# Seven half rows of weights, keys reloaded in quarters, three buffers in the projection, queries normalised on GpSimd

### Which function is being tuned?

```python
xn = layernorm(x)
# branch 1: 16 heads of 16, attention over all 4096 rows
def yat(x, w, b, alpha):
    dot = x @ w
    dist = sum(x*x, -1) + sum(w*w, 0) - 2*dot
    return (dot*dot / (dist + 1e-5) + b) * (sqrt(256) / log(257)) ** alpha
q, k, v = yat(xn, wq, bq, aq), yat(xn, wk, bk, ak), yat(xn, wv, bv, av)
sq = (q @ k.T) ** 2                              # per head, 4096 x 4096
w = softmax(sq / (|q|^2 + |k|^2 at the query's own row - 2*sq + 1e-5))
out1 = (w @ v) @ wo + bo
# branch 2: two layers over 2 x 2048 rows; 8 heads of 64, windows of 128
for l in range(2):
    q, k, v = split(shift(x) @ wqkv[l])
    q, k = rotary(l2norm(q) * qs, l2norm(k) * ks)
    x = x + softmax(mask(8 * q @ k.T)) @ v @ wo  # own window and the one before
    x = x + (a * gelu(g)) @ w2 + b2              # a, g from layernorm(shift(x)) @ w1 + b1
return x0 + out1 + x
```

### What does the change do?

Seven half rows replace three whole rows of weights; scores run 16 steps ahead and turning 12 behind. The keys are held once and reloaded in four quarters of three transfers each; the three parts are stored once instead of in eight copies, queries are stacked by seven or eight loads. In the projection several buffers become three, the quotient goes from VectorE to GpSimd and the bias with scale from VectorE to ScalarE; norm sums take one wide product. In branch 2 GpSimd multiplies the queries by their inverse norm, so the exponentials need no scale, and the row maxima come out negated. Slots of branch 2 move.

```diff
-Q_PARTS = (0, 0, 1, 1, 0, 2, 1, 2)
-K_PARTS = (0, 1, 0, 1, 2, 0, 2, 1)
+Q_PARTS = (0, 0, 0, 1, 1, 1, 2, 2)
+K_PARTS = (0, 1, 2, 0, 1, 2, 0, 1)
...
-PARTS_STORED = 16 * NB
+PARTS = 3
+PARTS_STORED = 16 * PARTS
...
-            for blk, part in enumerate(part_order[n]):
-                sp.dma_start(dram[n + "stack"][c * HPC:(c + 1) * HPC, blk * DH:(blk + 1) * DH, g * G:(g + 1) * G],
+            for part in range(PARTS):
+                sp.dma_start(dram[n + "stack"][c * HPC:(c + 1) * HPC, part * DH:(part + 1) * DH, g * G:(g + 1) * G],
                              t["parts"][part][:, b, :]).then_inc(s[f"parts{b}_stored"], 16)
...
+    def quotient(k):
+        b = k % 2
+        pool.wait_ge(s["inv"], k + 1)
+        pool.tensor_tensor(dsq[:, k % 3, :], dsq[:, k % 3, :], den[:, b, :], ALU.mult).then_inc(s["y0"], 1)
...
         dve.reciprocal(den[:, b, :], den[:, b, :]).then_inc(s["inv"], 1)
...
-        dve.tensor_tensor(y[:, b, :], dsq[:, b, :], den[:, b, :], ALU.mult).then_inc(s["y0"], 1)
-        dve.wait_ge(s["y0"], k + 1)
-        dve.tensor_scalar(y[:, b, :], y[:, b, :], t["bcol"][n][:, c:c + 1], scale[:, i:i + 1],
-                          ALU.add, ALU.mult).then_inc(s["y"], 1)
...
+    def finish(k):
...
+        act.activation(y[:, b, :], dsq[:, k % 3, :], ACT.Identity, bias=bias, scale=scale).then_inc(s["y"], 1)
+        act.activation(parts[0][:, k % 3, :], dsq[:, k % 3, :], ACT.Identity, bias=bias, scale=scale).then_inc(s["high"], 1)
...
-        for j in range(4):
-            col = (i * 4 + j) * H + c * HPC
-            mm = pe.matmul(ps[7][:, col:col + HPC], t["ysq"][:, k % 2, j * P:(j + 1) * P], t["sel"][:, :],
-                           start=True, stop=True)
-        mm.then_inc(s["norm_ps"], 1)
+        pe.matmul(ps[6][0:H, :], t["sel"][:, (1 - c) * HPC:(1 - c) * HPC + H], t["ysq"][:, k % 2, :],
+                  start=(k % 4 == 0), stop=(k % 4 == 3)).then_inc(s["norm_ps"], 1)
...
-NW = 3
+NW = 7
+KEYS = 2 * G
+K_LOADS = 16 * 3
...
-SCORES = 14
-ROW, TURN, WEIGH = 9, 10, 12
-TAKE_OUT, FOLD = 20, 21
+SCORES = 16
+ROW, TURN, WEIGH = 11, 12, 14
+TAKE_OUT, FOLD = 22, 23
...
-    return {"kst": [sb(f"k_stack{i}", [P, S], BF16) for i in range(2)],
+    return {"kst": sb("k_stack", [P, S], BF16),
...
-            "w": [sb(f"weights{i}", [P, S]) for i in range(NW)],
+            "w": [sb(f"weights{i}", [P, HALF]) for i in range(NW)],
...
+    def load_keys(h, c):
+        cols = slice(c * KEYS, (c + 1) * KEYS)
+        if h:
+            sp.wait_ge(s["filled"], SLOT["S", 8 * (NT * h - 1) + 2 * c + 1] + 1)
...
+        for blk in range(0, NB, 3):
+            rows = min(3, NB - blk) * DH
+            sp.dma_start(t["kst"][blk * DH:blk * DH + rows, cols],
+                         dram["kstack"][h, 0:rows, cols]).then_inc(s[f"k_loaded{c % 2}"], 16)
...
-        sp.dma_start(t["qst"][n % 4][:, :], dram["qstack"][h, :, i * P:(i + 1) * P]).then_inc(s[f"q_loaded{n % 4}"], 16)
+        for blk, part in enumerate(Q_PARTS):
+            sp.dma_start(t["qst"][n % 4][blk * DH:(blk + 1) * DH, :],
+                         dram["qstack"][h, part * DH:(part + 1) * DH,
+                                        i * P:(i + 1) * P]).then_inc(s[f"q_loaded{n % 4}"], 16)
...
-                           ACT.Exp, bias=f["ntop"][:, h:h + 1], scale=f["rinv"][:, h:h + 1],
+                           ACT.Exp, bias=f["ntop"][:, h:h + 1],
...
-            dve.tensor_reduce(f["top"][:, 2 * hp + e:2 * hp + e + 3:2],
+            dve.tensor_reduce(f["ntop"][:, 2 * hp + e:2 * hp + e + 3:2],
                               ps[e][:, :].rearrange("p (c n) -> p c n", c=2)[:, :, cols],
-                              AX.X, ALU.max).then_inc(s["tops"], 1)
-        hs4 = slice(2 * hp, 2 * hp + 4)
-        dve.wait_ge(s["tops"], 4 * i + hp + 2)
-        dve.scalar_tensor_tensor(out=f["ntop"][:, hs4], in0=f["top"][:, hs4], scalar=-1.0,
-                                 in1=f["rinv"][:, hs4], op0=ALU.mult, op1=ALU.mult).then_inc(s["neg_top"], 1)
+                              AX.X, ALU.max, negate=True).then_inc(s["neg_top"], 1)
...
     def rotate_q(i, step):
         if step == 0:
-            pool.wait_ge(s["sq_sums"], i + 1)
+            pool.wait_ge(s["rinv"], RSQRT_OPS * (i + 1))
             pool.wait_ge(s["roped"], i + 1)
+            pool.tensor_tensor(q3, q3, rinv[:, 0:FH].unsqueeze(2).broadcast_to([P, FH, FD]),
+                               ALU.mult).then_inc(s["q_rot"], 1)
```

More of the change, by code:

```diff
@@ L150, in project_tensors @@
          "xsq": sb("x_norms", [P, T]), "sq_junk": sb("sq_junk", [P, 2, D]), "xsq_T": sb("xsq_T", [P, DC, G]),
-         "dd": sb("dist_base", [P, 2, G]), "dsq": sb("dot_sq", [P, 2, G]), "den": sb("dist", [P, 2, G]),
+         "dd": sb("dist_base", [P, 3, G]), "dsq": sb("dot_sq", [P, 3, G]), "den": sb("dist", [P, 2, G]),
          "y": sb("yat", [P, 2, G]), "ysq": sb("yat_sq", [P, 2, G]), "r1": sb("split_rest", [P, 2, G]),
-         "parts": [sb(f"part{i}", [P, 2, G], BF16) for i in range(3)],
+         "parts": [sb(f"part{i}", [P, 3, G], BF16) for i in range(3)],
          "vaug": sb("values", [P, T, H, VW]),
@@ L159, in project_tensors @@
     return t
[L162 to L166, removed]
+PROJECT_SEMS = """weights xn_stored values_stored parts0_stored parts1_stored parts2_stored
+    stats normed power w_sums v_den v_inv den inv nsum
+    w_squares x_norm xT v_sq v_dist v_scaled x_sq dot_sq dist_base y high mid y_sq
+    w_sums_ps x_turned v_dot dot x_sums norm_ps sums_taken sums_turned
+    sel rstd unit v_y0 v_done y0 rest0 low"""
 def sp_project(sp, dram, t, s, xload):
@@ L220, in pool_project, with add_bias @@
     pool.memset(vaug[:, :, :, DH + 1:VW], 0.0)
-    pool.memset(vaug[:, :, :, DH:DH + 1], 1.0).then_inc(s["v_ones"], 1)
+    pool.memset(vaug[:, :, :, DH:DH + 1], 1.0).then_inc(s["sel"], 1)
+    def add_bias(i):
+        b = i % 2
+        if i == 0:
+            pool.wait_ge(s["w_sums"], 4)
+        pool.wait_ge(s["v_scaled"], i + 1)
+        pool.tensor_tensor(vaug[:, i, :, 0:DH], y[:, b, 0:D].rearrange("p (h d) -> p h d", h=H),
+                           t["brow"][:, :].rearrange("p (h d) -> p h d", h=H), ALU.add).then_inc(s["v_done"], 1)
     for i in range(T):
@@ L236, in pool_project @@
[L236 to L242, removed]
-        if k < NBLK:
[L244 to L248, removed]
+        pool.tensor_tensor(y[:, b, 0:D], dsq[:, i % 3, 0:D], den[:, b, 0:D], ALU.mult).then_inc(s["v_y0"], 1)
@@ new lines, in pool_project, with rest @@
+        if i:
+            add_bias(i - 1)
+    add_bias(T - 1)
+    def quotient(k):
+        b = k % 2
+        pool.wait_ge(s["inv"], k + 1)
+        pool.tensor_tensor(dsq[:, k % 3, :], dsq[:, k % 3, :], den[:, b, :], ALU.mult).then_inc(s["y0"], 1)
+    def rest(k):
+        b = k % 2
+        pool.wait_ge(s["y"], k + 1)
+        pool.wait_ge(s["high"], k + 1)
+        if k >= 2:
+            pool.wait_ge(s["low"], k - 1)
+        pool.tensor_tensor(r1[:, b, :], y[:, b, :], parts[0][:, k % 3, :], ALU.subtract).then_inc(s["rest0"], 1)
@@ L250, in pool_project, with low @@
+    def low(k):
+        b = k % 2
+        pool.wait_ge(s["mid"], k + 1)
+        if k >= 3:
+            pool.wait_ge(s[f"parts{k % 3}_stored"], PARTS_STORED * (k // 3))
+        pool.tensor_tensor(parts[2][:, k % 3, :], r1[:, b, :], parts[1][:, k % 3, :], ALU.subtract).then_inc(s["low"], 1)
+    for k in range(NBLK + 2):
+        if k < NBLK:
+            quotient(k)
+        if 1 <= k <= NBLK:
+            rest(k - 1)
+        if k >= 2:
+            low(k - 2)
     unit, nsum, ntmp = (a.rearrange("p t h -> p (t h)") for a in (keep["unit"][:, :, :], t["nsum"][:, :, :], t["ntmp"][:, :, :]))
-    pool.wait_ge(s["norms_kept"], 1)
+    pool.wait_ge(s["nsum"], NG + 1)
@@ L282, in dve_project @@
     dve.wait_ge(s["power"], POWER_OPS)
-    dve.tensor_scalar(brow[:, :], brow[:, :], scale[:, 2:3], None, ALU.mult).then_inc(s["bv_scaled"], 1)
-    dve.wait_ge(s["w_sums"], 1)
-    dve.wait_ge(s["x_norm"], T)
+    dve.tensor_scalar(brow[:, :], brow[:, :], scale[:, 2:3], None, ALU.mult).then_inc(s["w_sums"], 1)
+    for i, n in enumerate("qk"):
+        dve.tensor_scalar(t["bcol"][n][:, :], t["bcol"][n][:, :], scale[:, i:i + 1], None,
+                          ALU.mult).then_inc(s["w_sums"], 1)
     for i in range(T):
         b = i % 2
+        dve.wait_ge(s["v_dist"], i + 1)
+        dve.wait_ge(s["v_dot"], i + 1)
         dve.wait_ge(s["v_sq"], i + 1)
@@ L323, in dve_project @@
         dve.reciprocal(den[:, b, :], den[:, b, :]).then_inc(s["inv"], 1)
-        dve.wait_ge(s["inv"], k + 1)
         if k >= 2:
[L326 to L329, removed]
-        dve.tensor_tensor(y[:, b, :], dsq[:, b, :], den[:, b, :], ALU.mult).then_inc(s["y0"], 1)
-        dve.wait_ge(s["y0"], k + 1)
-        dve.tensor_scalar(y[:, b, :], y[:, b, :], t["bcol"][n][:, c:c + 1], scale[:, i:i + 1],
-                          ALU.add, ALU.mult).then_inc(s["y"], 1)
[L334 to L338, removed]
+            take_sums(k - 2)
```

(144 more changed lines are left out.)

138 lines of the change are left out of this document (65 added, 73 removed).

### Where does the old version spend its time?

One profiled execution on the slowest core, in us unless ns is written; L12 is line 12 of the kernel. 1 busy time (PEld: TensorE's weight loads), 2 busy tenths in 40 slices (PEclk: granted clock), 3 DMA queues, 4 the chain that ended last, 5 costly groups with the idle time before them and its releaser, 6 DMA issues.

```text
span 8435.7 us, 190473 instructions
## 1 busy us (share of the span) xinstructions
PE 7588.8 (90%) x70400; PEld 4898.4 (58%) x70400; DVE 7407.1 (88%) x11015; ACT 6651.4 (79%) x13815; POOL 7174.6 (85%) x6846
## 2 busy tenths in 40 slices
PE   6579999999999999999999999999999999999998
PEld 3245556556556655655655566565555656555555
DVE  7679889988988998898898899889989888988986
ACT  2378888888888888888888888888888888888885
POOL 4388888888888888888888888888888888888885
PEclk7689999999999999999999999999999999999999
DMA  3610000000000000000000000000000000000002
GB/s 84 160 44 7 15 7 15 8 6 16 7 15 7 15 7 6 15 8 15 7 18 24 8 15 8 15 7 7 15 7 15 7 15 7 7 15 7 8 6 86
DMA packets 311172, 160.64 MB, mean 19 GB/s; under 512 B 219534, under 2 KB 305124, under 8 KB 308196
## 3 DMA queue, kind: packets, MB, share of 16 engines
q1 hardware_dynamic: 310244, 148.46, 6.4%
HBM read 85.48 MB, written 62.91 MB: 18 GB/s over the span
## 4 chain that ended last, share of the span: by engine, by line
PE 27%; POOL 22%; DVE 21%; issue 16%; ACT 12%; DMA 0%; SPq 0%; DVEq 0%; POOLq 0%; ACTq 0%
DVE weights L785 9%; PE rotating_ps L645 8%; POOL pair L849 6%; DVE inverse_ps L775 5%; ACT weights_T L716 4%; POOL weights L843 4%; PE second_ps L1173 4%; PE rotating_ps L649 3%; POOL quad L851 3%; PE out_ps L660 3%; PE rotating_ps L631 3%; ACT weights L699 2%; POOL oct L855 2%; DVE f_top L1407 2%; DVE f_ntop L1412 2%
## 5 line engine op out<-in xcount | busy, mean ns | idle before, releaser
L716 ACT ACTIVATE weights_T<-rotating_ps 128x512 f32<-128x512 f32 x4096 | 2511.3, 613 | 1209.0 <-PE rotating_ps L649 1191.1
L699 ACT ACTIVATE weights<-rotating_ps,score_unit 128x512 f32<-128x512 f32 x4096 | 2895.8, 707 | 35.3 <-PE rotating_ps L631 35.3
L849 POOL TENSOR_TENSOR pair<-weights 128x1024 f32<-128x1024 f32 x1024 | 2423.1, 2366 | 485.6 <-issue 315.2
L645 PE MATMUL rotating_ps<-ident,weights 128*128 128x128 f32 x16384 | 2611.0, 282 | 241.1 <-ACT top_row L710 128.8
L645 PEld LDWEIGHTS rotating_ps<-ident,weights 128*128 128x128 f32 x16384 | 1876.4, 145 | 888.4 <-ACT weights_T L716 243.5
L758 DVE RECIPROCAL inverse_ps<-oct 128x256 f32<-128x256 f32 x1024 | 1802.7, 1760 | 386.5 <-POOL oct L855 311.7
L785 DVE CUSTOM_DVE_ANT_1 weights<-weights,inverse_ps,row_top 128x1024 f32<-128x1024 f32 x1536 | 1898.4, 1236 | 14.3 <-issue 0.7
L631 PE MATMUL rotating_ps<-k_stack,q_stack 128*128 128x512 bf16 x4096 | 1586.3, 388 | 217.8 <-ACT weights_T L716 184.5
L843 POOL TENSOR_SCALAR weights<-weights 128x1536 f32<-128x1536 f32 x1024 | 1508.9, 1474 | 94.7 <-ACT weights L699 8.9
L649 PE MATMUL rotating_ps<-top_row,minus_ones 128*128 128x512 bf16 x4096 | 1569.2, 383 | 0.0
L775 DVE TENSOR_TENSOR inverse_ps<-inverse_ps,pair 128x512 f32<-128x512 f32 x2048 | 1427.3, 697 | 125.0 <-DVE row_top L785 2.9
(11 more groups left out here) (215 smaller groups left out, 8030.6 us busy)
## 6 DMA issues: line engine op xcount, KB each, us to landing
scratch_qstack<-part SPq DMA_DIRECT2D x128, 128.0 KB
scratch_kstack<-part SPq DMA_DIRECT2D x128, 128.0 KB
k_stack<-scratch_kstack SPq DMA_DIRECT2D x16, 1024.0 KB, 5.1
q_stack<-scratch_qstack SPq DMA_DIRECT2D x512, 32.0 KB, 1.8
scratch_values<-values SPq DMA_DIRECT2D x16, 512.0 KB, 7.3
head_values<-scratch_values SPq DMA_DIRECT2D x16, 512.0 KB, 6.0
f_rope_in<-in_rope SPq DMA_DIRECT2D x64, 128.0 KB, 2.2
x_tiles<-in_x SPq DMA_DIRECT2D x8, 512.0 KB, 7.5
```

The source lines that it names most:

```text
L645: pe.matmul(out[:, j * P:(j + 1) * P], w[n % NW][:, c * P:(c + 1) * P], const["ident"][:, :], start=(j == 0), stop=False, is_transpose=Tru ...
L699: act.activation(w[n % NW][:, j * G:(j + 1) * G], bank(("S", 8 * n + j))[:, :], ACT.Square, scale=keep["unit"][:, tile, h:h + 1]).then_inc ...
L716: act.activation(pt[m % NPT][:, :], bank(("T", m))[:, :], ACT.Exp).then_inc(s["emptied"], 1)
L849: pool.tensor_tensor(pair[:, :], d[:, 0:Q2], d[:, Q2:HALF], ALU.mult).then_inc(s["pairs"], 1)
```

### What were the times without the change?

| what | before |
|---|---|
| time, median of 3 runs | 8434.32 us (8431.64 to 8434.32) |
| the profiled execution's own time | 8437.41 us |
| span of its trace | 8435.7 us |
| busy share PE, DVE, POOL, ACT | 90%, 88%, 85%, 79% |
| query and key blocks of the projection | from 151 to 408 us |
| DMA engines' busy share, 180 to 360 us | 0.60 to 0.66 |
| granted TensorE clock, 180 to 360 us and 600 to 8000 us | 0.67 to 0.70 and 0.99 |
| PE busy of 1500 us, 6500 to 8000 us | 1383.63 us (92%) |

### What was expected?

VectorE, with TensorE close behind, was to bound the projection; no single engine was full in the main stage. 8434 - 102 (projection) - 85 (main stage) + 7 (loads, end steps) = 8254 us, range 8130 to 8360.

### Faster or slower?

The changed kernel takes 8078.02 us (median of 4 runs, 8072.74 to 8079.78), the kernel before 8434.32 us.

A forecast was written before the change was run, and what follows sets the result against it.

The forecast's parts named there:

- Storing three parts instead of eight: Projection, query and key blocks: ends ScalarE's 138 us wait for stores; 257 us become 165, saving 92 us.
- 165: Projection's 32 query and key blocks: time taken in us, between about 130 for VectorE's work and 190 for TensorE's.
- the values: Values in the projection: some 10 us more saved, beside 92 us in the query and key blocks.
- The new loads at the start: Smaller key and query loads at the start and two more steps at the end: cost about 7 us.
- 85 us: Main stage: gain taken as 1.1% of 7820 us.
- the rotating banks: Main stage, between TensorE and ScalarE: they stay three, so most of TensorE's waits stay; no separate size.
- The extra half row: Main stage: more room from VectorE's maximum through turning, scores and products; no size apart from the stage's 85 us.
- the ring: Main stage, from VectorE's maximum through turning, scores and products: gets more room; no size apart from the stage's 85 us.
- bursts of branch 2: Main stage: they stop the ring less once it has more room; no size of their own.
- VectorE was to drop 110 us of scaled maxima: Main stage: VectorE no longer makes the scaled maxima, 110 us of its work.
- GpSimd to take 54 us: Main stage: GpSimd takes one more product per window, about 1.04 us each or 54 us.
- The rival: GpSimd paces main stage; keys held once stall 15 head changes 10 us each; projection gains 40: about 8610 us; slower 0.05.

The follow-up runs named there:

- run 18: Not a run's label: scores run 18 steps ahead, turning 10 behind; changed kernel with branch 2 old 8171.57 us, with only its slots old 8118.77 us.

### Why the direction was right and the size wrong

**Storing three parts instead of eight was forecast to end ScalarE's wait for the stores, and the projection to save 102 us.** Right in the sum and the wait. The blocks of queries and keys took 161 us (131.5 to 292.4), against a forecast of 165 and 257 before; the wait fell from 138.2 to 16.6 us; the blocks began 19 us earlier, where 10 had been forecast for the values. The first score came 115 us earlier, and a kernel with everything of the main stage but the loads put back took 8322 us, a ratio of 0.9865: 114 us. The new loads at the start, with two more steps at the end, were taken to cost 7 us and cost nothing that can be seen (24.1 us from the last norm sum to the first score before, 24.5 after; 78.1 and 74.7 us from the last weighing to the end). That 165 was so near is in part luck. It was taken, without working, between 130 us of VectorE's own work and 190 us that TensorE was thought to need, with 1.04 us for every pass; that is the mean of the queries' passes, and the keys' took 0.82 us. After, VectorE was busy 132 us of the blocks and TensorE 117. Which edit of the projection gave how much was not tried.

**The main stage was forecast to gain 85 us, since the rotating banks between TensorE and ScalarE stay three and most of TensorE's waits with them.** This is the step that failed: the 85 us were 1.1% of the stage, a size worked out from no row, and the stage gained 239 us, 3.0%. The waits on the banks did stay, TensorE's for ScalarE's exponentials and squares even grew from 237.5 to 301.1 us between 1500 and 7500 us (139.2 + 80.2 + 18.1 before, 186.4 + 77.0 + 28.3 + 9.4 after). But TensorE's other waits did not stay: 98.4 us for the row of maxima, 23.1 us for the rotated queries and keys and 15.3 us for the heads' scaling went to 2.1 us in all. Its waits sum to 444.8 us for 389.5 rows before and to 350.1 us for 401 rows after, 1.14 and 0.87 us a row, which is 138 us over 512 rows. The forecast read that TensorE was busy 92% and took most of the remainder as belonging to the banks; it did not sort the waits by what lay behind them. TensorE's waits before and then after, 1500 to 7500 us (L631 and L723 are the scores, L645 and L736 the turning):

```profile
PE rotating_ps L631 <- ACT weights_T L716: 139.2, 365, 0.7
PE rotating_ps L645 <- ACT top_row L710: 98.4, 96, 2.0
PE rotating_ps L645 <- ACT weights_T L716: 80.2, 242, 0.7
```

```profile
PE rotating_ps L736 <- ACT weights_T L808: 186.4, 301, 1.2
PE rotating_ps L723 <- ACT weights_T L808: 77.0, 154, 0.8
```

The trace after lists 3016 of 4096 scores; a missing record can make a wait look longer, not shorter. In the kernel with scores 18 steps ahead and turning 10 behind, whose trace lists all scores, TensorE's waits for ScalarE's exponentials and squares sum to 320 us.

**The extra half row was said to give the ring more room, so that bursts of branch 2 stop it less.** Right as to the room, and this is the main cause of what the main stage gained: seven half rows with all the room ahead (scores 18 steps ahead, turning 10 behind) and branch 2 untouched took 8172 us where six took 8322 us, 1.88 points of the time before or 159 us by itself, nearly twice what was forecast for ring and branch 2 together. VectorE's wait for octs, 1500 to 7500 us, went from 205.5 us with six to 70.6 with seven. Before its products of pairs GpSimd idled 250.2 us with six, which the profile puts down to nothing, as the forecast said; the timelines show that nearly all of it, with 78.5 us listed as its own work, was waiting for ScalarE's last denominators of the half row. With seven none of that is left, and 106.2 us of waiting for VectorE stand in its place. GpSimd's waits with six and then with seven:

```profile
POOL pair L941 <- issue: 250.2, 158, 2.4
POOL pair L941 <- POOL weights L935: 78.5, 129, 1.0
```

```profile
POOL pair L941 <- DVE inverse_ps L867: 106.2, 151, 1.5
```

So the room that counts is that of the scores: they come early enough that ScalarE has the denominators ready when GpSimd comes to them. That bursts of branch 2 had made ScalarE late is not shown. In the kernel before, between 1500 and 7500 us, ScalarE did work of branch 2 in the 5 us ahead of 142 of the 285 products that waited for it, and ahead of 392 of the 492 that did not; what made it late stays open. The Trainium skill, "Perfetto Trace Analysis", section "Optimization Strategy", says that the same gap repeating on an engine that should be saturated can mean that there is not enough SBUF for the next tile. By that rule GpSimd's 268 us of idling before pairs belonged in the price of the ring. The runs agree that one more buffer ends that gap; the 159 us it gave are less than the row.

**VectorE was to drop 110 us of scaled maxima and GpSimd to take 54 us.** The operations changed as said: the scaled maximum is gone, and GpSimd multiplies queries in 1043 ns, 64 times. What it is worth depends on the rest: 0.63 points or 53 us where scores run 18 steps ahead and turning 10 behind (8172 to 8119 us), 139 us at 16 and 12 (8217 to 8078 us). GpSimd had room for the extra work: its busy share rose from 85% to 90%.

**That the slots of branch 2 move was given no price.** It should have had one. In this kernel every engine takes its work in program order, and a slot of branch 2's interleaved work is a promise that its data are there. Once TensorE turns two steps later, VectorE runs further ahead of it: the time from a row's maximum on VectorE to TensorE's use of it, between 3000 and 4300 us, has a median of 2.3 us before and 9.3 us with the old slots and scores 16 steps ahead, turning 12 behind. VectorE then stands at the gate product of branch 2 (a times gelu(g)), 119.3 us of 6000 for ScalarE's gelu and 82.3 us for TensorE's last matmul of a, and the kernel takes 8302 us. With the new slots the lag is 6.4 us and the time 8078 us. That this stop is what the old slots cost is not shown: with the feed-forward part's slots alone moved, VectorE stood 116.7 us at the layer norm in place of the gelu, and 68 of the 224 us came back. Where turning stays 10 behind, the same old slots cost 0.16 points (8119 against 8096 us), within the intervals. So the slots gain nothing of their own that is clear of the intervals; they let the ring be shared out as 16 and 12, and that in turn is only 0.21 points better than 18 and 10, again with overlapping intervals.

**The rival, that GpSimd paces the main stage and that keys held once stall each change of head, did not come.** Before, GpSimd itself stood 330 of 6000 us for ScalarE's denominators, which is not what the engine that paces a stage would do. The main stage with new loads and everything else old takes 7998 us from its first score to the end against 8004 us. GpSimd's share of the chain that ended last fell from 22% to 2%; by itself that proves little, as it is 1% also in the kernel of 8382 us with branch 2 put back.

Summed in points of the time before: projection 1.35, the seventh half row 1.88, the operations of branch 2 0.63, the slots 0.16, the split 0.21; that is 4.23, or 357 us. This is one order of making the changes, and the terms depend on it: in the order ring at 16 and 12 first, the ring would count as a loss of 61 us. Of the 239 us of the main stage, 138 us are found in TensorE's waits and at most some 26 us in its clock (below); the rest was not attributed, as after's trace lacks a part of its matmul records.

### What carries over to other kernels?

Where several engines in program order hand one another a ring of buffers and the chain that ended last is spread evenly over them, look for what one more buffer is worth in all waits that cross the ring, and not at the busiest engine alone: here none of the four was busy over 90%. A wait that the profile puts down to nothing can be read from the other engines' timelines, by what ends just before it. After changing how far stages run ahead, look again at every hand-placed slot of interleaved work, since a change of two steps turned a gain of 159 us into a loss of 61. Test the parts of such a change in pairs: put back one at a time, each seemed to be the whole cause.

### What did the runs show of the hardware?

**A small operation of VectorE waits for GpSimd.** The scaled maximum of before reads two tensors in SBUF and makes four numbers a partition; it took 0.16 to 1.83 us. VectorE's timeline and then GpSimd's, before:

```profile
3115.91 1.79 DVE L1412 SCALAR_TENSOR_TENSOR f_ntop<-f_top,f_rinv 128x4 f32<-128x4 f32 x1
```

```profile
3115.33 2.35 POOL L849 TENSOR_TENSOR pair<-weights 128x1024 f32<-128x1024 f32 x1
```

It ends at 3117.70 us, when GpSimd's product ends (3117.68). In the 20 cases between 3000 and 4300 us it ended within 0.03 us of the end of GpSimd's tensor product that was running, but for the one where GpSimd began a product with a constant at the same moment: that one took 0.16 us. The Trainium skill, "SBUF — State Buffer", section "SBUF: two separate sides", says that a VectorE operation with two inputs in SBUF and a GpSimd operation that reads SBUF exclude each other for the whole instruction. These rows agree, and they say what the change removed: 132 us of VectorE (128 operations in the whole trace), most of it waiting, as an undisturbed one takes 0.16 us.

**After short waits TensorE worked at half the clock.** Two stretches of the kernel with branch 2's operations alone put back (the window and its length; busy time of TensorE, its weight loads, VectorE, ScalarE and GpSimd; the granted clock; the DMA engines' share and GB/s):

```profile
1022.00:1026.20 4.20, 1.73 (x19) 0.71 (x11) 3.99 (x5) 4.20 (x13) 3.95 (x4) 0.90 0.02 3
1026.20:1029.70 3.50, 3.43 (x25) 2.12 (x26) 3.22 (x7) 1.94 (x5) 3.28 (x3) 0.50 0.00 0
```

TensorE is busy 1.73 of 4.2 us, with waits of 1.00 and 1.35 us for ScalarE, and then works at half the clock, 1.2 GHz, for 6.8 us. The trace's clock records between 520 and 7900 us sum to 130 us at that level before, 79 after, 304 with branch 2 put back, 280 with its operations put back, 222 with its slots put back, and none with the changed branch 2 and the room all ahead. At most half of such time is lost, by an estimate that takes TensorE as busy throughout: 26 us of the gain, and 101 of the 139 us that the old operations cost with scores 16 ahead and turning 12 behind.
